# A four-layer graph network on one core: layer 0's weighing moved onto the dots in PSUM, two tiles that wait by column groups, and a softmax done relation by relation

## The edit

In layer 0 the weighing takes the bent dots in PSUM as its second operand and writes them back to PSUM; the cells from DRAM enter only in the last product. The order on VectorE is now bend, weigh, multiply within each quarter. Tiles 22 and 23 wait with one count for each of the 7 groups, computed on VectorE from the edges' ends (23 more operations of 1 x 128 before the loop). In layer 1 the maximum, the two subtractions and the last addition go relation by relation (784 columns), with a copy of the loops' scores and the maximum in PSUM; both exponentials are released together after them. One set of five semaphores is replaced by another that already exists.

```diff
@@ -60,6 +60,7 @@
 CELLS = ROWS * NP
 FILL = [NT, NT + 1] + list(range(NT)) + list(range(NT + 2, NT + T // PB))
 EARLY = 4
+LATE = (22, 23)
 ORDER = sorted(range(NT + T // PB), key=lambda t: (t + 1) / NT if t < NT else (t - NT + 1) / (T // PB))
 UNITS = T // 4
 W2 = HID + D
@@ -282,6 +283,7 @@
         hot_p = arena[:, 23800:23800 + 2 * K * P // 2].bitcast(BF16).rearrange("p (a c) -> p a c", c=P)
         hot_i = arena[:, 24900:24900 + 2 * K * NT // 2].bitcast(BF16).rearrange("p (a c) -> p a c", c=NT)
         words0 = arena[:, 26200:26200 + NG * 2 * K].bitcast(I32).rearrange("p (g w) -> p g w", w=2 * K)
+        due_late = arena[0:1, 25200:25200 + GW * P].bitcast(I32).rearrange("o (u p) -> o u p", p=P)
         words0f = area(26200, NG, 2 * K)
 
 
@@ -365,7 +367,6 @@
         agg_in = sem("agg_in")
         loops_in, arrived = ([sem(f"{name}{b}") for b in range(NBATCH)] for name in ("loops_in", "arrived"))
         rows_up = sem("rows_up")
-        ends_in2 = [sem(f"ends_in2_{b}") for b in range(NBATCH)]
         result_out = sem("result_out")
 
         padded, zeroed, consts = sem("padded"), sem("zeroed"), sem("consts")
@@ -553,12 +554,17 @@
                     clear_window(4 + at // 3)
                 if at >= 3:
                     sp.wait_ge(summed0, at - 2)
-                if tile < NT:
+                if tile in LATE:
+                    lasts = [sp.value_load(due_late[0:1, u, tile * 5 + 4:tile * 5 + 5], min_val=16 * K, max_val=NW * 16 * K) for u in range(GW)]
+                    for u in range(GW):
+                        sp.wait_ge(added[u], lasts[u])
+                elif tile < NT:
                     last = sp.value_load(due[0:1, tile * 5 + 4:tile * 5 + 5], min_val=16 * K, max_val=NW * 16 * K)
                 else:
                     last = (tile - NT + 1) * (PB // W) * 16 * K
-                for u in range(GW):
-                    sp.wait_ge(added[u], last)
+                if tile not in LATE:
+                    for u in range(GW):
+                        sp.wait_ge(added[u], last)
                 sp.dma_start(cells[:, at % 3, :], weights0[0:CELLS, :].rearrange("(r n) c -> r (n c)", n=NP)[tile * P:tile * P + P, :]
                              ).then_inc(cells_in[at % 3], 16)
 
@@ -781,7 +787,7 @@
                 gather("2", tab2, g2, M_SRC, s)
             quads(pool, gather2)
             whole_segments(2, state2, 2, open_sum[:, 0:2 * D])
-            collect_batches(state2, eidx, agg2, ends_in2)
+            collect_batches(state2, eidx, agg2, arrived)
 
 
             for b in range(NBATCH):
@@ -1700,8 +1706,14 @@
 
 
             dve.wait_ge(turned0, 2)
-            ends = cT[0:1, 0:P]
+            ends, group, rounds = cT[0:1, 0:P], cin[0:1, :], open_sum[0:1, :]
             step(dve.tensor_scalar(ends, bank(3)[0:1, 0:P], 1.0, None, ALU.max))
+            step(dve.tensor_scalar(group, ends, 1.0 / (P * K), -0.5 - 0.5 / (P * K), ALU.mult, ALU.add))
+            step(dve.tensor_scalar(group, group, ROUND, -ROUND, ALU.add, ALU.add))
+            for u in range(GW):
+                step(dve.tensor_scalar(rounds, group, 1.0 / GW, (GW - u) / GW - (GW - 1) / 2 / GW, ALU.mult, ALU.add))
+                step(dve.tensor_scalar(rounds, rounds, ROUND, -ROUND, ALU.add, ALU.add))
+                step(dve.tensor_scalar(due_late[:, u, :], rounds, 1.0, 16.0 * K, ALU.max, ALU.mult))
             step(dve.tensor_scalar(ends, ends, 1.0 / (P * W), -0.5 - 0.5 / (P * W), ALU.mult, ALU.add))
             step(dve.tensor_scalar(ends, ends, ROUND, -ROUND, ALU.add, ALU.add))
             tally.done(dve.tensor_scalar(due[:, :], ends, 16.0 * K, 16.0 * K, ALU.mult, ALU.add), due_set)
@@ -1737,37 +1749,38 @@
                                   (wlr_full[D:D + 1, :, :], sides_b[D:D + 1, :, :]), (wla_full[D:D + 1, :, :], att_b[D:D + 1, :, :])):
                 tally.done(dve.tensor_copy(weights, bias), wa_set)
 
-            def weigh0(at, c):
-
-                place, columns = at % 3, slice(c * NP // 4, (c + 1) * NP // 4)
-                if c == 0:
-                    dve.wait_ge(cells_in[place], at // 3 * 16 + 16)
-                dve.scalar_tensor_tensor(out=cells[:, place, columns], in0=per_src[:, columns], scalar=limit[:, ORDER[at]:ORDER[at] + 1],
-                                         in1=cells[:, place, columns], op0=ALU.min, op1=ALU.mult).then_inc(weighted, 1)
-
             def dots_of(c):
 
                 return psum[:, 4 + c % 2 * 2:6 + c % 2 * 2, 0:NP // 8]
+
+            def halves_of(rows):
+
+                return rows.rearrange("p (b n) -> p b n", b=2)
 
             def bend0(at, c):
 
                 dve.wait_ge(signs, at * 4 + c + 1)
                 dve.scalar_tensor_tensor(out=dots_of(c), in0=dots_of(c), scalar=sc[:, 11:12],
-                                         in1=signed[:, c % 2, :].rearrange("p (b n) -> p b n", b=2), op0=ALU.mult, op1=ALU.max).then_inc(bent, 1)
+                                         in1=halves_of(signed[:, c % 2, :]), op0=ALU.mult, op1=ALU.max).then_inc(bent, 1)
+
+            def weigh0(at, c):
+
+                dve.wait_ge(bent, at * 4 + c + 1)
+                dve.scalar_tensor_tensor(out=dots_of(c), in0=halves_of(per_src[:, c * NP // 4:(c + 1) * NP // 4]), scalar=limit[:, ORDER[at]:ORDER[at] + 1],
+                                         in1=dots_of(c), op0=ALU.min, op1=ALU.mult).then_inc(weighted, 1)
 
             def similarity0(at, c):
 
-                weights = cells[:, at % 3, c * NP // 4:(c + 1) * NP // 4].rearrange("p (b n) -> p b n", b=2)
+                weights = halves_of(cells[:, at % 3, c * NP // 4:(c + 1) * NP // 4])
+                if c == 0:
+                    dve.wait_ge(cells_in[at % 3], at // 3 * 16 + 16)
                 dve.wait_ge(weighted, at * 4 + c + 1)
-                dve.wait_ge(bent, at * 4 + c + 1)
                 dve.tensor_tensor(weights, weights, dots_of(c), ALU.mult).then_inc(work0, 1)
 
             for at in range(TILES):
-                weigh0(at, 0)
                 for c in range(4):
                     bend0(at, c)
-                    if c < 3:
-                        weigh0(at, c + 1)
+                    weigh0(at, c)
                     similarity0(at, c)
             dve.wait_ge(summed0, TILES)
             dve.tensor_scalar(total0.rearrange("d (c n) -> d c n", c=4), psum[:, 0:4, 0:NP // 8], 1.0, None, ALU.mult).then_inc(sums_taken, 1)
@@ -1924,15 +1937,19 @@
             segment_totals(0, v1, f1, R, "max", beside(2, neg), lambda: beside(4, neg_last), tmp, lambda: penalty(bank(2, 2)[:, 0:T]),
                            lambda: beside(2, first_last))
             loop_of_edge = ds[:, :, R:2 * R].rearrange("p t r -> p r t")
-            step(dve.tensor_tensor(f1, f1, loop_of_edge, ALU.max))
-            step(dve.tensor_tensor(v1, v1, f1, ALU.subtract))
-            dve.sem_inc(soft_in, 1)
-            step(dve.tensor_tensor(loop_of_edge, loop_of_edge, f1, ALU.subtract))
-            dve.sem_inc(soft_in, 1)
+            loop_scores, maximum = bank(2, 2)[:, 0:T], bank(4, 2)[:, 0:T]
+            for r in range(R):
+                step(dve.tensor_copy(loop_scores, loop_of_edge[:, r, :]))
+                step(dve.tensor_tensor(maximum, f1[:, r, :], loop_scores, ALU.max))
+                step(dve.tensor_tensor(v1[:, r, :], v1[:, r, :], maximum, ALU.subtract))
+                step(dve.tensor_tensor(loop_of_edge[:, r, :], loop_of_edge[:, r, :], maximum, ALU.subtract))
+            dve.sem_inc(soft_in, 2)
             dve.wait_ge(soft_exp, 1)
-            segment_totals(2, v1, f1, R, "sum", starts_up, lambda: beside(4, nl), tmp, lambda: bank(2, 2)[:, 0:T], lambda: bank(2, 2)[:, 0:T])
+            segment_totals(2, v1, f1, R, "sum", starts_up, lambda: beside(4, nl), tmp, lambda: beside(2, first_last), lambda: bank(2, 2)[:, 0:T])
             dve.wait_ge(soft_exp, 2)
-            step(dve.tensor_tensor(f1, f1, loop_of_edge, ALU.add))
+            for r in range(R):
+                step(dve.tensor_copy(loop_scores, loop_of_edge[:, r, :]))
+                step(dve.tensor_tensor(f1[:, r, :], f1[:, r, :], loop_scores, ALU.add))
             dve.sem_inc(soft_in, 1)
 
             step(dve.tensor_reduce(alpha1, v1.rearrange("p r t -> p t r"), AX.X, ALU.add))
@@ -2112,7 +2129,7 @@
             beats2n = Beats(dve, node_vec[4], 1)
 
             def stage2(b):
-                dve.wait_ge(ends_in2[b], 16 * NB)
+                dve.wait_ge(arrived[b], 2 * 16 * NB)
                 need(dve, turned_m, b)
                 dve.tensor_scalar(mst2, agg2[:, bass.ds(b * NB, NB), :], 1.0, None, ALU.mult).then_inc(staged_m, 1)
                 if b:
```

## The computation

```python
# layer 0
Wh = h @ W + b
sc = softplus(deg_coeff[0] * deg_v + deg_coeff[1])
dot = sum(Wh[row] * Wh[col], -1)
sim = dot / maximum(norm(Wh[row]) * norm(Wh[col]), EPS)
base = adj_v * sc * (row != col)
prop_pos = segment_sum((base * relu(sim))[:, None] * Wh[col], row)
prop_neg = segment_sum((base * -relu(-sim))[:, None] * Wh[col], row)
out0 = scale * (coeff[0] * prop_pos + coeff[1] * prop_neg + coeff[2] * Wh)
# layer 1, for each of 8 relations r; every node has a loop edge in each
e = leaky_relu(s[src] + d[dst], 0.2)          # s = h @ W[r] @ a_src[r], d likewise
m = segment_max(where(mask, e, -inf), dst)
w = where(mask, exp(e - m[dst]), 0)
alpha = w / segment_sum(w, dst)[dst]
out1 += segment_sum(alpha[:, None] * (h @ W[r])[src], dst) + bias[r]
```

## Baseline

| what | value |
|---|---|
| time, median of 3 runs | 5141.49 us (5140.48 to 5144.65) |
| profiled execution | 5139.28 us, span 5137.5 us |
| busy share PE / DVE / ACT / POOL | 53% / 77% / 15% / 69% |
| chain that ended last, by engine | POOL 39%, issue 19%, PE 17%, DVE 13%, DMA 8% |
| layer 0's tile loop on VectorE | 645.97 us to 1159.8 us, of which three waits for loads, 113.1 us |
| L1763 straight after the L1755 that it reads | starts 1.16 us after it; independent operations start 0.96 us apart |
| softmax in layer 1, 128 x 6272 operations L1927, L1928, L1930, L1935 | 10.75, 6.69, 10.98, 10.75 us |
| running sums L1698 | first at 1901.34 us, last ends at 2274.63 us |
| last gather of layer 1 | starts at 2266.77 us |

### One profiled run, no edit

The page is one execution under the profiler, slowest core; times in us unless marked ns, Lnnn a source line. Parts: engine busy times, 40 slices in busy tenths (PEclk is TensorE's granted clock), DMA queues, the critical chain, the costliest instruction groups (busy, mean ns, idle before and its releaser), DMA issues.

```text
span 5137.5 us, 62046 instructions
## 1 busy us (share of the span) xinstructions
PE 2720.2 (53%) x10695; PEld 1352.5 (26%) x10695; DVE 3940.7 (77%) x10565; ACT 789.2 (15%) x2017; POOL 3541.7 (69%) x3645
## 2 busy tenths in 40 slices
PE   5844266436775000013544444456787777729992
PEld 4532122104665000002211111132333333313331
DVE  8866999646999986646777777755788878789993
ACT  0000022210000025521222222220000000003331
POOL 4777777754777877777777777756777777715562
PEclk9999987668999555557677766678889998869996
DMA  9420167413222146635888888837999999928980
GB/s 350 147 90 9 46 225 256 143 64 118 54 52 54 41 136 203 202 88 197 277 286 290 284 281 287 289 124 252 311 310 305 311 310 311 308 96 311 331 317 21
DMA packets 458298, 1038.77 MB, mean 202 GB/s; under 512 B 129582, under 2 KB 247830, under 8 KB 428141
## 3 DMA queue, kind: packets, MB, share of 16 engines
q1 hardware_dynamic: 167594, 579.38, 31.4%
q0 software_dynamic: 131968, 217.09, 15.0%
q10 hardware_dynamic: 158658, 241.42, 13.5%
HBM read 559.03 MB, written 476.15 MB: 201 GB/s over the span
## 4 chain that ended last, share of the span: by engine, by line
POOL 39%; issue 19%; PE 17%; DVE 13%; DMA 8%; DVEq 1%; ACT 1%; POOLq 0%; SPq 0%; ACTq 0%
POOL arena L696 22%; POOL weights L735 16%; DMA arena<-tab,ring 7%; PE psum L1308 6%; PE psum L1309 5%; PE psum L1389 3%; DVE arena L2242 1%; DVE arena L1698 1%; DVE arena L2069 1%; DVE arena L1963 1%; DVE arena L2073 1%; DVE arena L2055 1%; DVE arena L1848 1%; DMA ring<-meta 1%; DVE arena L2171 1%
## 5 line engine op out<-in xcount | busy, mean ns | idle before, releaser
L696 POOL DMA_INDIRECT arena<-tab,ring x2352 | 2311.3, 983 | 717.3 <-issue 701.5
L1308 PE MATMUL psum<-arena,ident 128*128 128x512 f32 x1176 | 745.2, 721 | 799.6 <-DMA arena<-tab,ring 523.6
L1698 DVE SCALAR_TENSOR_TENSOR arena<-arena,ns 128x64 f32<-128x64 f32 (+2 forms) x2351 | 870.0, 370 | 192.9 <-ACT arena L934 53.0
L735 POOL DMA_INDIRECT weights<-arena x784 | 805.4, 1027 | 291.4 <-issue 238.7
L1309 PE MATMUL psum<-arena,ident 128*128 128x512 f32 x1176 | 687.8, 671 | 0.0
L1308 PEld LDWEIGHTS psum<-arena,ident 128*128 128x128 f32 x1176 | 251.7, 227 | 1184.0 <-issue 993.2
L805 POOL TENSOR_TENSOR arena<-arena,score 128x256 f32<-128x256 f32 x294 | 230.6, 809 | 256.8 <-issue 125.0
L1389 PE MATMUL psum<-arena,ident 128*128 128x512 f32 x784 | 361.4, 607 | 63.9 <-DVE arena L2242 63.5
L2171 DVE SCALAR_TENSOR_TENSOR arena<-psum,rowb 128x1024 f32<-128x1024 f32 x196 | 239.1, 1220 | 200.7 <-PE psum L1309 200.1
L1309 PEld LDWEIGHTS psum<-arena,ident 128*128 128x128 f32 x1176 | 262.7, 223 | 357.4 <-issue 357.4
L1272 PE MATMUL psum<-agg,arena 128*128 128x200 bf16 x2352 | 236.6, 251 | 118.5 <-DVE arena L1821 118.5
(11 more groups left out here) (416 smaller groups left out, 4131.9 us busy)
## 6 DMA issues: line engine op xcount, KB each, us to landing
put<-zero SPq DMA_DIRECT2D x98, 1040.0 KB
arena<-put SPq DMA_DIRECT2D x98, 1040.0 KB
spill<-arena ACTq DMA_DIRECT2D x98, 1024.0 KB, 5.7
arena<-spill SPq DMA_DIRECT2D x98, 1024.0 KB
state<-arena ACTq DMA_DIRECT2D x147, 512.0 KB, 4.7
weights<-zero SPq DMA_DIRECT2D x32, 1600.0 KB, 18.4
arena<-weights SPq DMA_DIRECT2D x32, 1600.0 KB, 7.6
put<-zero SPq DMA_DIRECT2D x14, 3584.0 KB
```

The source lines that it names most:

```text
L696: pool.indirect_dma_start(out=rows[:, h, k, :], out_offset=None, in_=table[:, :], in_offset=bass.IndirectOffsetOnAxis(ap=ring[:, h, word + ...
L735: pool.indirect_dma_start(out=weights0[:, :], out_offset=bass.IndirectOffsetOnAxis(ap=words0[:, g, k:k + 1], axis=0), in_=words0f[:, g, K ...
L1308: pe.matmul(place, lhsT=ident[:, :], rhs=rows_of[0][:, s, columns, 0:width], start=True, stop=False)
L1698: beats.add(dve.scalar_tensor_tensor(out=rows[:, s, k, :], in0=before, scalar=mark(ns, g, k), in1=rows[:, s, k, :], op0=ALU.mult, op1=ALU. ...
```

## Timing with the edit

New time over old: 0.9858, so faster.

| what | before | after |
|---|---|---|
| median | 5140.98 us (4 runs, 5139.27 to 5144.65) | 5070.63 us (4 runs, 5059.49 to 5077.38) |
| profiled execution, span | 5137.5 us | 5068.2 us |
| last scatter of layer 0 starts | 1113.19 us | 1068.87 us |
| layer 0's sums are combined (L1778, now L1791) | 1177.36 us | 1118.45 us |
| from there to the last gather of layer 1 | 1089.4 us | 1053.7 us |

The ratio is 0.9858 with a 95% interval of 0.9846 to 0.9871: faster by 70 us. In the two traces 58.9 us of it lie in layer 0, 7.7 us in layer 1, and 2.7 us in the rest, where no work is changed.

The account below looks back on a forecast made before the run. GpSimd's scatters and VectorE's tiles alternate as layer 0's bound; in layer 1 VectorE's running sums take over from GpSimd's gathers. 5141.5 - 58 (layer 0) - 7 (layer 1) = 5076 us; predicted 5077 us, range 5055 to 5106.

Parts of the forecast that it names:

- Layer 0's sum: Layer 0: the tile loop, which ended at 1160 us, would end by the supply at 1102 us, giving about 58 us.
- the stall removed: Layer 0 tile loop: scatters no longer stretched beside the weighing, about 1.65 us for each of 29 tiles, 48 us.
- The small operations ahead of the loop: Before layer 0's tile loop: some 23 small steps on VectorE, costing 7 us.
- A tile: Layer 0 on VectorE: three dependent operations per quarter, 13.0 us, about 13.8 with waits, against 12.5 before.
- The wait by column groups: End of layer 0: waiting by groups for tiles 22 and 23 buys next to nothing, as VectorE is late there.
- The forecast of the end: Layer 0 loop's end by the supply: 1074 + 2 x 13.8 = 1102 us.
- Layer 1, forecast 7 us: Layer 1: running sums, unhindered, end 24 us earlier; 16 are spent on VectorE, so about 7 us are left.
- GpSimd's 35 us: Layer 1's softmax: four long VectorE operations held GpSimd about 35 us.
- VectorE's softmax: Layer 1: becomes 16 us longer in all, from more operations and a now awaited exponential of 5.3 us.
- The 48 operations: Layer 1's softmax on VectorE: 48 operations near 1 us each, 49 us against 39.
- the 24 - 16 = 8 us: Layer 1: running sums end 24 us earlier unhindered, 16 of these spent on VectorE's longer softmax; about 7 us left.
- The case for a loss: Dependent PSUM operations cost more: at 16.5 us a tile layer 0's loop ends at 1181 us, total 5165; slower 0.03.

## Review

### Why the prediction was right, and where two of its steps were not

**The main cause.** The forecast was 5077 us (range 5055 to 5106), the time measured 5071. The kernel went from 5141 to 5071 us chiefly because the weighing in layer 0 got an operand in PSUM. Before, some four scatters of GpSimd in each tile, those that began shortly before or during a weighing with all tensors in SBUF, took 1.25 to 1.6 us in place of 0.96 us. With only the weighing put back into SBUF, in the new order, the scatters' mean rose from 974 to 1055 ns, the last scatter came 48.6 us later, layer 0 ended 50.7 us later and the kernel took 5116.4 us, on a chip where the kernel before took 5136.57 us. That the scatter is held by the operation itself is seen in its end: it finishes 0.83 us after the weighing does. It is not the output's place that counts: the product of weights and dots also writes SBUF, but reads one operand from PSUM, and the scatters beside it keep 0.96 us. The Trainium skill, in "GPSIMD Engine Reference", section "Key points", says that GpSimd shares its SBUF interfaces with VectorE and contends with VectorE instructions that have two SBUF inputs; this case's traces agree, with 1.52 us against 0.95 us for one scatter.

**Layer 0's sum, forecast 58 us, measured 58.9 us.** Of its terms, the stall removed was forecast as 48 us and measured as 44.3 us (last scatter 1113.19 to 1068.87 us). The small operations ahead of the loop were forecast at 7 us; the loop starts 7.8 us later (653.76 in place of 645.97 us). A tile was forecast at 13.8 us and took 13.3: the first 30 tiles run from 653.76 to 1052.34 us. The bubble between two dependent operations was taken as 0.2 us from the operation that reads a PSUM result in the trace before; here most starts lie 1.09 us apart, against 0.96 us for independent operations, a bubble of 0.13 us. The sum came out closer than its terms: the last load was there at 1077.66 us and not at 1074, and the work behind it took 23.2 us and not two tiles of 13.8, as two operations of it had run ahead.

**The wait by column groups was forecast to buy "next to nothing"; this was wrong, it gives 13.5 us.** With all seven groups awaited again for tiles 22 and 23 the last scatter came at the same time (1069.05 us) but three tiles and not two stood behind it, and layer 0 ended at 1131.90 us in place of 1118.45. The prediction compared when VectorE would finish all 32 tiles (1094 us) with the supply (1102 us) and called VectorE late. What counts is where VectorE stands when the last scatter lands. By its own numbers tile 23, the 30th in order, would be due at 653 + 29 x 13.8 = 1053 us, 21 us before the last data at 1074: it would have to wait unless its load is released earlier. The forecast of the end, 1074 + 2 x 13.8, silently counted two tiles behind the last scatter, which is true only with the wait by groups. So the number came out right and the credit went to the wrong part.

**Layer 1, forecast 7 us, measured 7.7 us, with errors that cancel.** GpSimd's 35 us were read rightly: the last gather comes 35.7 us earlier within the layer. That VectorE's running sums would take over as the bound is shown by GpSimd's 28.14 us of idling before it may read the last state. But VectorE's softmax was mis-sized: from the first of the changed operations to the first running sum it takes 161.0 us (1708.88 to 1869.92) against 132.8 before, 28.2 us more and not 16. The 48 operations were put at 1 us each; the ones that touch the loops' scores, which lie 16 elements apart, take 1.47 us (the copies) and 1.46 to 1.63 us (the subtractions that write them back). On the other side the running sums took 341.0 us (1869.92 to 2210.89), where they had taken 373.3 us with waits for the gathers and were put at 350 us without them. The prediction let them catch up with the gathers at 2227.6 us and so left out two waits ahead of that, the idle times at the end of these lines of the kernel before:

```profile
2214.38 3.21 DVE L1698 SCALAR_TENSOR_TENSOR arena<-arena,ns 128x64 f32<-128x64 f32 x8 [3.26 <-ACT arena L934]
2224.40 3.20 DVE L1698 SCALAR_TENSOR_TENSOR arena<-arena,ns 128x64 f32<-128x64 f32 x8 [6.81 <-ACT arena L934]
```

Counted from layer 0's end the running sums therefore end only 4.8 us earlier than before, not the 24 - 16 = 8 us of the prediction. The other 2.9 us come from what lies behind them: from their end to the node stage it was 8.6 us, as GpSimd came to the last state only at 2280.50 us, and is 5.7 us now. So the 7 us were right in part by luck. With the whole-width softmax put back, the stage grew by 8.3 us and the kernel took 5078.96 us, on the chip where the kernel before took 5136.57 us.

**The case for a loss.** The prediction's 5165 us, for 16.5 us a tile, does not follow from its own terms: 1181 - 1160 = 21 us on 5141.5 are 5162.5 us, and the layer 1 term is a gain. The tile of 13.3 us left this case unused.

**What stays open.** How much of the 44 us in layer 0 could be had in another way was not tried. For the softmax, pieces of 784 columns in SBUF without copies made the layer's stage 11.6 us shorter than the changed kernel's in the traces, at a total that can't be told apart (ratios to the kernel before of 0.9851 and 0.9858); so the PSUM copies there are not shown to be worth their time. The 2.7 us in the rest of the kernel are not a gain of the change: the same stretch took 2848.1 to 2858.1 us in the traces of the four variants, whose code there is the same.

### What to carry to other kernels

Where GpSimd issues indirect transfers on the critical path, look at which VectorE operations run beside its long ones: giving one tensor operand a place in PSUM, at nearly the same duration on VectorE (1056 against 1044 ns), can be worth far more than it costs there. Here the cost was the dependence on the operation in front, which made a tile 13.3 us long in place of 12.5. Then ask anew what stands behind the last event of the supply: an engine that is behind on average can still be waiting at the end, and loads released by finer counts take work out of that tail. When the stall of one engine is removed by longer work on another, only the difference to the next bound is gained, 8 us of 36 here.

### What was not expected of the hardware

A gather beside a VectorE operation that reads two tensors in SBUF is held until that operation ends, seen for lengths from 0.97 to 10.98 us, and not slowed in proportion. In the kernel before:

```profile
1779.34 6.69 DVE L1928 TENSOR_TENSOR arena<-arena 128x6272 f32<-128x6272 f32 x1
1780.45 6.40 POOL L696 DMA_INDIRECT arena<-tab,ring  x1 [0.31 <-issue]
```

It ends at 1786.85 us, 0.82 us after the operation at 1786.03 us. Length alone does not do it: beside a reduction as long, which reads one tensor in SBUF, a gather kept its 0.94 us in the same trace:

```profile
1859.55 10.97 DVE L1938 TENSOR_REDUCE score<-arena 128x784 f32<-128x6272 f32 x1
1860.54 0.94 POOL L696 DMA_INDIRECT arena<-tab,ring  x1 [0.31 <-issue]
```

With the softmax done in pieces of 784 columns, all in SBUF, a gather beside the 1.47 us piece at 1711.89 us ended 0.83 us after, at 1714.19 us. The next gather began at 1714.49 us, 0.08 us into a piece of 1.51 us, was held past that piece, and then finished at 1716.69 us although another piece had started at 1715.95 us. So the hold takes in only an early part of a gather, and splitting one long operation into pieces lets one gather through at a time: 20 of 36 us were won back by pieces alone. Beside the running sums, which also read two tensors in SBUF but last only about 0.28 us each, GpSimd's transfers stayed at 0.94 us on average in the changed kernel (239.73 us for 254 instructions between 1870 and 2217 us). Why these short operations hold nothing that can be seen stays open.
